# Expert routing spread by broadcast DMA through DRAM, with a second vector multiply from SBUF

## The edit

Routing weights are no longer split in two parts and spread by a matmul. They are transposed on TensorE, copied by ACT to 16 rows, stored to a DRAM buffer (`routes`), and loaded back by SyncE as a broadcast: two DMAs per expert pair, each 64 rows x 512 tokens, into a ring of eight SBUF tiles. The second multiply on DVE reads that ring and the first product, both in SBUF. The layer norm of the expert stage goes from DVE to ACT (with a shift made on POOL). All remainders of the hidden values are now made on POOL, one step later in its program. Routing arithmetic for the next pass is at n = 0 to 3 (before: 3, 4, 6, 7). In the last body of attention, layer norm, transposes and logits of the first passes come earlier, weight preparation is interleaved with it, and part of the output projection stands ahead of the last probability transposes.

```diff
+            def load_spread(quad, n):
+                for a in range(2):
+                    sp.dma_start(ring[a * MID:(a + 1) * MID, n, :],
+                                 routes[bass.ds(quad, 1), 2 * n + a, :].to_broadcast([MID, QT])
+                                 ).then_inc(spread_in[n], 16)
+            def quad_body(quad, first):
+                route_ready(quad + 1)
+                for n in range(8):
+                    if n == 6 and not first:
+                        store_out(quad - 1)
+                    sp.wait_ge(scaled, 8 * quad + n + 1)
+                    load_spread(quad + 1, n)
...
             def quad_body(quad, first, ahead):
                 for n in range(BLOCKS):
+                    if n > 0:
+                        hid_low(quad, n - 1)
...
+                    if n == BLOCKS - 1:
+                        hid_low(quad, n)
+                        if ahead:
+                            x2_low(quad + 2)
...
+                    if last and s == 3:
+                        pe.wait_ge(attn_copied, group - 1)
+                        add_heads(1 - parity, range(8 * r, 8 * r + 8))
...
-            def spread(quad, n):
-                q = n % 2
-                if n == 0:
-                    pe.wait_ge(route_copied, quad + 1)
-                    pe.wait_ge(sel_made, 1)
-                    at_least(pe, prod_made, BLOCKS * quad)
-                nc.tensor.matmul(spread_bank[q][:], sel[:, n, :], route_t, start=True, stop=True
-                                 ).then_inc(up_done, 1)
...
+            def layer_norm2(quad, into):
+                act.wait_ge(rstd2_made, 2 * quad + 2)
...
+            def route_out(quad):        
                 act.wait_ge(route_turned, quad + 1)
-                copy(route_t, src[:]).then_inc(route_copied, 1)
+                at_least(act, route_stored, 16 * quad)
+                copy(route_t, route_bank[0:EXPERTS, :]).then_inc(route_copied, 1)
+                act.wait_ge(route_copied, quad + 1)
+                act.dma_start(routes[bass.ds(quad, 1)].rearrange("q e t -> (q e) t"), route_t).then_inc(route_stored, 16)
...
             def product(quad, n):
                 dve.wait_ge(silu_made, step_no + 1)
...
                     nc.vector.tensor_tensor(hid[:, place(n)], up_bank[n % 2][:], sg[:, n % 3], ALU.mult
                                             ).then_inc(prod_made, 1)
+                    dve.wait_ge(spread_in[n], 32 * (quad + 1))
                     dve.wait_ge(prod_made, step_no + 1)
-                    nc.vector.tensor_tensor(hid[:, place(n)], spread_bank[n % 2][:], hid[:, place(n)], ALU.mult
-                                            ).then_inc(hid_made, 1)
+                    nc.vector.tensor_tensor(hid[:, place(n)], hid[:, place(n)], ring[:, n, :], ALU.mult
+                                            ).then_inc(scaled, 1)
...
-                    if n == 3 and not last:
-                        fix_logits(quad + 1, misc)
-                    if n == 4 and not last:
-                        pick_experts(quad + 1)
-                    if n == 6 and not last:
-                        mark_experts(quad + 1)
-                    if n == 7 and not last:
-                        split_route(quad + 1)
+                    if n == 0 and ahead >= 1:
+                        fix_logits(quad + 1, x2_bank)
+                    if n == 1 and ahead >= 1:
+                        pick_experts(quad + 1)
+                    if n == 2 and ahead >= 1:
+                        mark_experts(quad + 1)
+                    if n == 3 and ahead >= 1:
+                        split_route(quad + 1)
```

More of the change, by code:

```diff
@@ L32, in xattn_moe_kernel @@
 def xattn_moe_kernel(nc, x, xt_in, ctx_in, ctx_t_in, mask, Wq, Wk, Wv, Wo_t, bo, gate_t, w_gate, w_up, w_down,
-                     ws_down, out):
+                     ws_down, routes, out):
     PAIRS = x.shape[1]
@@ L262, in _, with route_ready, store_out @@
             sp.dma_start(wd_raw[0:MID, 1024:1152], ws_down).then_inc(ffn_in, 16)
-            with sp.Fori(0, QUADS) as quad:
+            def route_ready(quad):
+                sp.wait_ge(route_stored, 16 * (quad + 1))
+            def load_spread(quad, n):
[3 more added lines that the diff above has]
+                                 ).then_inc(spread_in[n], 16)
+            def store_out(quad):
                 sp.wait_ge(out_made, quad + 1)
                 sp.dma_start(out[:, bass.ds(4 * quad, 4), :], out_sb).then_inc(out_stored, 16)
+            def quad_body(quad, first):
[5 more added lines that the diff above has]
+                    load_spread(quad + 1, n)
+            sp.wait_ge(ffn_lo_made, 4)
+            route_ready(0)
+            for n in range(8):
+                load_spread(0, n)
+            quad_body(0, True)
+            with sp.Fori(1, QUADS - 1) as quad:
+                quad_body(quad, False)
+            store_out(QUADS - 2)
+            store_out(QUADS - 1)
             sp.wait_ge(out_stored, 16 * QUADS)
@@ L359, in body @@
                     late = last and s >= 1
+                    if last and s == 1:
+                        split_ctx(group + 1, 1 - parity, i + parity)
                     if not (last and s == 3):
@@ L362, in body @@
                         shift(pair + 1, (s + 1) % 2, halves)
+                        if last and s == 1:
+                            weight_low(0)
+                        if last and s == 2:
+                            weight_low(2)
                         normalise(pair + 1, (s + 1) % 2, halves)
+                        if last and s == 1:
+                            weight_low(1)
                     if r == 0 and not last:
@@ L367, in body, with weight_low @@
                         deviations(i + 1)
-                    if r == 1 and not first:
+                    if last and s == 3:
+                        pool.wait_ge(scores_done, 2 * PAIRS)
+                        nc.gpsimd.memset(route_fill, 0.0).then_inc(route_filled, 1)
+                    if r == 1 and not first and not last:
                         deviation2(group - 2)
-                    if r == 1 and not (last and parity == 1):
+                    if r == 1 and not last:
                         split_ctx(group + 1, 1 - parity, i + parity)
[L372 to L386, removed]
+                    if last and s == 3:
+                        weight_low(3)
+            def weight_low(k):
+                hi, lo, raw = ffn_parts[k]
+                pool.wait_ge(ffn_hi_made, k + 1)
+                nc.gpsimd.tensor_tensor(lo, raw, hi, ALU.subtract).then_inc(ffn_lo_made, 1)
             body(0, True, False)
@@ L413, in hid_low, with quad_body @@
                                         ALU.subtract).then_inc(hid_lo_made, 1)
[L415 to L424, removed]
-            x2_low(0)
[L426 to L431, removed]
+            def quad_body(quad, first, ahead):
+                for n in range(BLOCKS):
+                    if n > 0:
+                        hid_low(quad, n - 1)
+                    if n in (3, 4, 5, 6) and first:
+                        deviation2(GROUPS - 7 + n)
+                    if n == BLOCKS - 1:
+                        hid_low(quad, n)
+                        if ahead:
+                            x2_low(quad + 2)
+            x2_low(0)
+            x2_low(1)
+            quad_body(0, True, True)
+            with pool.Fori(1, QUADS - 2) as quad:
+                quad_body(quad, False, True)
+            quad_body(QUADS - 2, False, False)
+            quad_body(QUADS - 1, False, False)
         @block.tensor
@@ L617, in body @@
                         project_keys(into, j0 + 1, key_bank[1])
+                    if last and s == 2:
+                        logits(0, key_bank[0])
                     if last and s == 3:
                         pe.wait_ge(masked, 2 * PAIRS)
-                        turn_x2(0, score_bank[1])
+                        turn_x2(1, x2_bank, xn2)
+                        turn_attn(GROUPS - 2, acc[:, GT:2 * GT])
                     if r == 0 and not first:
@@ L628, in body @@
                         project_keys(into, j0 + 3, key_bank[3])
-                    if not (first and parity == 0):
+                    if not (first and parity == 0) and not (last and s == 3):
                         if r == 0:
@@ L636, in body @@
                         add_heads(1 - parity, range(8 * r, 8 * r + 8))
-                    if last and s == 3:
-                        pe.wait_ge(x2_made, GROUPS - 2)
-                        logits(0, score_bank[0])
+                    if last and s == 1:
+                        pe.wait_ge(keys_copied, 8 * GROUPS)
+                        turn_x2(0, key_bank[0], xn2_first)
                     pe.wait_ge(pt_lo_made, 2 * pair + 2)
@@ L655, in _, with gate_up @@
             body(BODIES - 1, False, True)
[L657 to L665, removed]
+            def gate_up(quad, n, ahead=True):
```

(192 more changed lines are left out.)

139 lines of the change are left out of this document (54 added, 85 removed).

## The computation

```python
x = x + attention(layernorm(x), ctx, ctx, mask, causal, Wq, Wk, Wv, Wo, bo)   # 16 heads of 64
x = x + moe(layernorm(x))

def moe(x):                                  # T = 4096, H = 128, M = 64, E = 16
    shared = (silu(x @ ws_gate) * (x @ ws_up)) @ ws_down
    scores = sigmoid(x @ gate_w.T)           # T x E
    topk_w, topk_idx = top_k(scores, 2)
    topk_w = topk_w / (topk_w.sum(-1) + 1e-20) * 2.5
    route = zeros(T, E).at[arange(T), topk_idx].set(topk_w)
    g = einsum('th,ehm->etm', x, w_gate)     # every expert for every token
    u = einsum('th,ehm->etm', x, w_up)
    eo = einsum('etm,emh->eth', silu(g) * u, w_down)
    return einsum('te,eth->th', route, eo) + shared
```

## Where the time went without the edit

| what | us |
|---|---|
| time, median of 3 runs (lowest, highest) | 564.86 (564.54, 565.03) |
| profiled execution: its own time | 563.87 |
| profiled execution: span | 562.0 |
| busy over the span: PE, DVE, ACT, POOL | 529.4, 454.1, 327.0, 319.0 |
| 442 to 464 us (expert stage), busy of 22 us: PE, DVE, ACT, POOL | 20.95, 17.72, 11.31, 11.61 |
| from the first add of a pass's result (410.5) to the sixth (528.0), per pass | 23.5 |
| PE in the expert stage, waiting for the routing's remainder before its transpose, 6 times | 6.7 |
| layer norm of the expert stage on DVE (L1089), 395 to 562 us, 23 instructions | 8.7 |
| 345 to 350 and 350 to 355 us: PE busy of 5 us; granted clock | 0.78, 5.00; 0.79, 0.52 |
| DMA over the span | 16.62 MB, 29 GB/s |

### Its profile

The page is one execution under the profiler, slowest core; times in us unless marked ns, Lnnn a source line. Parts: engine busy times, 40 slices in busy tenths (PEclk is TensorE's granted clock), DMA queues, the critical chain, the costliest instruction groups (busy, mean ns, idle before and its releaser), DMA issues.

```text
span 562.0 us, 11119 instructions
## 1 busy us (share of the span) xinstructions
PE 529.4 (94%) x3388; PEld 420.3 (75%) x3388; DVE 454.1 (81%) x1062; ACT 327.0 (58%) x599; POOL 319.0 (57%) x314
## 2 busy tenths in 40 slices
PE   7989999999999999999999984898999999999996
PEld 4767787887887887877878854786878777787774
DVE  5699887887888878878878888669797797977865
ACT  2657666666656756756666654534645546455463
POOL 2646657647647656656666644635645556455551
PEclk9999999999999999999999998799999999999999
DMA  8041011011001101101100300000000000000001
GB/s 256 18 149 38 2 38 39 6 33 37 17 20 37 32 5 37 37 0 37 37 0 28 119 1 1 1 1 1 0 20 0 19 19 0 19 0 19 19 0 39
DMA packets 10502, 16.62 MB, mean 30 GB/s; under 512 B 1714, under 2 KB 5874, under 8 KB 10354
## 3 DMA queue, kind: packets, MB, share of 16 engines
q1 hardware_dynamic: 9840, 15.05, 8.5%
q10 hardware_dynamic: 642, 1.32, 0.7%
HBM read 14.27 MB, written 2.10 MB: 29 GB/s over the span
## 4 chain that ended last, share of the span: by engine, by line
PE 70%; DVE 17%; issue 6%; ACT 3%; POOL 2%; DVEq 1%; DMA 1%; ACTq 0%; POOLq 0%
PE bank L438 14%; PE bank L440 14%; PE bank L439 14%; PE bank L479 9%; PE bank L499 8%; PE bank L488 5%; DVE keys L1216 4%; PE bank L691 2%; DVE picked L1193 1%; DVE r_lo L938 1%; PE bank L529 1%; PE bank L537 1%; DVE craw L1228 1%; DVE marked L1188 1%; PE bank L459 1%
## 5 line engine op out<-in xcount | busy, mean ns | idle before, releaser
L412 POOL TENSOR_TENSOR r_lo<-keys,r_hi 128x512 fp32r<-128x512 f32 (+1 forms) x69 | 89.4, 1300 | 85.4 <-ACT r_hi L767 85.4
L938 DVE TENSOR_TENSOR r_lo<-bank,r_hi 128x512 fp32r<-128x512 f32 x128 | 79.4, 682 | 35.3 <-ACT r_hi L767 35.3
L767 ACT ACTIVATE r_hi<-bank 128x512 fp32r<-128x512 f32 (+1 forms) x136 | 70.8, 602 | 63.0 <-PE bank L499 53.3
L342 POOL TENSOR_TENSOR probs<-probs,inv 128x512 f32<-128x512 f32 x62 | 64.5, 1061 | 74.8 <-DVE inv L1035 74.8
L334 POOL TENSOR_TENSOR probs<-probs,row_max 128x512 f32<-128x512 f32 x62 | 64.8, 1045 | 49.2 <-DVE row_max L1019 49.2
L438 PE MATMUL bank<-ct_hi,m_hi 128*128 128x256 f32 x256 | 76.3, 298 | 0.7 <-POOL ct_lo L315 0.7
L767 ACT ACTIVATE keys<-bank 128x512 f32<-128x512 f32 x128 | 72.7, 591 | 6.8 <-PE bank L440 4.8
L438 PE MATMUL bank<-r_hi,b_hi 128*128 128x256 f32 x256 | 73.8, 288 | 0.0
L439 PE MATMUL bank<-r_hi,b_lo 128*128 128x256 f32 x256 | 73.3, 286 | 0.0
L440 PE MATMUL bank<-r_lo,b_hi 128*128 128x256 f32 x256 | 73.1, 286 | 0.0
L440 PE MATMUL bank<-ct_lo,m_hi 128*128 128x256 f32 x256 | 72.5, 283 | 0.0
(11 more groups left out here) (139 smaller groups left out, 1284.7 us busy)
## 6 DMA issues: line engine op xcount, KB each, us to landing
craw<-in_ctx SPq DMA_DIRECT2D x32, 128.0 KB, 2.8
ctr<-in_ctx_t SPq DMA_DIRECT2D x16, 128.0 KB, 2.3
xt<-in_x_t SPq DMA_DIRECT2D x16, 128.0 KB, 2.4
out_x<-craw SPq DMA_DIRECT2D x8, 256.0 KB, 2.0
xall<-in_x SPq DMA_DIRECT2D x1, 1536.0 KB, 7.1
keys<-in_w_gate SPq DMA_DIRECT2D x1, 576.0 KB, 3.4
keys<-in_wk ACTq DMA_DIRECT2D x2, 256.0 KB, 4.7
keys<-in_wq SPq DMA_DIRECT2D x2, 256.0 KB, 4.1
```

What stands on the lines that cost most here:

```text
L342: nc.gpsimd.tensor_tensor(part, part, inv[:, 8 * half:8 * half + 8].unsqueeze(2).to_broadcast([P, 8, SEQ]), ALU.mult).then_inc(probs_made, 1)
L412: nc.gpsimd.tensor_tensor(hid_lo[0:rows, at], hid[0:rows, at], hid_hi[0:rows, at], ALU.subtract).then_inc(hid_lo_made, 1)
L767: copy = lambda dst, src: nc.scalar.activation(dst, src, ACT.Copy)
L938: sub = lambda dst, a, b: nc.vector.tensor_tensor(dst, a, b, ALU.subtract)
```

## Forecast, written ahead of the run

TensorE was taken to set the expert stage's pace, DVE second. From 564.9 us, less 14.7, 5 and 3, plus 1, came 543 us; 8 us of new TensorE stalls made 551 us, range 539 to 567 us.

## Timing with the edit

The kernel now needs 4.5% more time.

The changed kernel takes 590.49 us (median; 589.49 to 590.99), against 564.70 us (564.43 to 565.03) for the kernel before on the same chip. The ratio is 1.045 (95% interval 1.044 to 1.047): slower by 25.8 us, where 551 us was forecast.

The account below looks back on a forecast made before the run.

Parts of the forecast that it names:

- the matmuls left out save 14.7 us: Expert stage, TensorE: 64 spread matmuls go, one per expert pair and pass, at 0.23 us each, saving 14.7 us.
- Its sum without anything given back on DVE: Whole kernel: savings and the added end cost taken alone, before DVE's longer work and new stalls, give 543 us.
- Earlier routing arithmetic: Expert stage: routing work earlier in the pass recovers about 5 of 6.7 us that TensorE waited for the routing's remainder.
- The multiply waits 0.5 us on average for POOL: DVE's second multiply, both inputs in SBUF, excludes POOL's work: mean wait 0.5 us, eight multiplies adding 4 us per pass.
- about 1 us of new TensorE stalls per pass: Expert stage: fuller DVE and three steps in a row with routing arithmetic stall TensorE some 1 us per pass, 8 us in all.
- 20 us on DVE against 21 us on TensorE: Expert-stage pass: DVE was forecast to need 20 us and TensorE about 21 us.
- The rival, 570 us: Each multiply waits 1.0 us on average for POOL; DVE about 24 us, pass 24.5 us, 570 us; chance of slower 0.19.
- The hand-over from attention gains 3 us: Half of an attention group's output projection runs ahead of transposes that waited 5.75 us; taken as 3 us gained.
- the end costs 1 us: Kernel end: the last remainders go from DVE to POOL, which adds about 1 us.
- the DMAs stay hidden but for the first pass: The route's store and broadcast load have about four steps of slack and stay hidden, except in the first pass.

## Review

### Why the prediction was wrong

**The main cause.** Two things make the change slower, each by 21 to 26 us. First, the second multiply of DVE now reads both operands from SBUF and excludes POOL's subtractions: it takes 1.22 us instead of 0.69 us. Second, the routing work has new places in the pass: its arithmetic on DVE stands in steps 0 to 3, and TensorE's logits are the last thing in a pass. They wait for a copy on ACT, which stands behind ACT's copy of DVE's last multiply, and the next pass's first matmuls stand behind the logits. So DVE idles some 5 us at each start of a pass until TensorE serves it again. A pass takes 28.9 us instead of 23.5 us. With the multiply's operand in PSUM alone the kernel took 569.6 us, with the routing taken later alone 566.8 us, with both 544.1 us, against 590.5 us for the change. The first and the third leave the routing weights out of the result. How much of the second part is the logits' place and how much the arithmetic's was not run apart, so the way around through the logits is read from the trace and not shown by a run of its own.

**TensorE sets the pace, and the matmuls left out save 14.7 us.** Wrong for the changed kernel, where TensorE is busy 96.6 of 115.6 us in four steady passes; right once both obstacles are gone. Then it is busy 61.7 of 63.3 us in three passes, and a pass takes 21.1 us, 2.4 us less than before. The forecast's 14.7 us, with 5 us of waits recovered, makes 2.5 us for each of eight passes. Its sum without anything given back on DVE was 543 us, and that kernel took 544.1 us.

**Earlier routing arithmetic recovers 5 of the 6.7 us in which TensorE waited for the route.** Wrong. The six waits grew from 6.7 to 14.0 us, and one of 7.2 us came in the first pass, because TensorE takes the transpose at the fifth step (n = 4) where DVE, already late, has just made its input. Moving only that transpose two steps back removed the wait, and the time stayed at 590.3 us: the wait was a symptom.

**The multiply waits 0.5 us on average for POOL.** Right: 1.224 - 0.691 = 0.53 us. The forecast had it from two pairs of instructions. The 1.02 to 1.05 us that it gives for POOL's undisturbed multiply stand in none of the rows it names; the page before has 1.061 us as the mean of 62. The Trainium skill, "SBUF — State Buffer", sections "Who interferes with whom" and "Summary: rules for kernel authors", says that a DVE instruction with two SBUF inputs contends with a GpSimd instruction that reads SBUF, and that the one that comes second is blocked until the first is done. This trace agrees for single pairs: 0.69 us where POOL is idle, 2.11 us where POOL has two operations in a row, and 0.757 us on average once POOL's subtractions are cut to 8 columns. In the 2.11 us the multiply also sat through a POOL operation that, by the trace, started 0.26 us after it.

**This costs about 1 us of new TensorE stalls per pass, 8 us in all.** This is the step that failed. Undoing both things gave back 46.4 us: the operand cost 20.9 us in the new order, and the new places of the routing another 23.7 us, or 25.5 us when the multiply is short. The forecast compared sums of busy time, 20 us on DVE against 21 us on TensorE. Its 20 us was right (83.04 us in four passes, 20.8 us each). But it held a DVE that is nearly full to be harmless, and it did not ask which work in a pass stands behind which on the in-order engines. The old kernel shows how much hangs on that: an SBUF operand for the multiply, put there alone, took it to 1.11 us and cost only 7.1 us.

**The rival, 570 us.** It had the direction and the right engine, but blamed a wait of 1.0 us per multiply. The wait was half of that, and the loss of 25.8 us nearly five times the 5.3 us that 570 us would have meant.

**The hand-over from attention gains 3 us, the end costs 1 us, and the DMAs stay hidden but for the first pass.** The first pass starts 7.4 us earlier (353.75 instead of 361.11 us), but at the end of that pass only 2.4 us are left. In it DVE waited 3.60 us for the first broadcast load, and TensorE 7.20 us for the second route. The end grew by 0.95 us. After the first pass no multiply waits for a load, though the kernel moves 33.69 MB instead of 16.62 MB.

**The clock.** It was no term of the forecast. In the steady passes of the changed kernel the granted clock averages 0.87, against 1.00 before and with both obstacles removed. It falls after TensorE's waits: after the one of 7.20 us it was 0.50 from 380 to 385 us, the lower level of 1.2 GHz. It went back to 1.00 when the waits went. What it adds can be estimated: for the same 98 or so matmuls of a pass TensorE is busy 24.2 us in the changed kernel and 20.6 us with both obstacles removed. So some 3.6 of the 7.8 us between these two passes are slower matmuls that follow the waits, and not waits.

### What to carry to other kernels

- An operand moved from PSUM to SBUF is not free on DVE while POOL works on SBUF. Price it from the trace with pairs that overlap, and then ask where the delay lands.
- Comparing busy sums says little of a pipeline of in-order engines. Walk once around the pass boundary: if the leading engine's last work needs the follower's last result through a third engine, and its next work stands behind that, each pass pays the whole way round. Here the new places of the routing cost 25.5 us even with DVE busy only 16.3 us of a pass.
- Waits of TensorE can cost twice, once as waits and once as a lower clock behind them.
- A long wait at one instruction may only be the place where lateness is noticed. Move that instruction alone before blaming it.

### What the runs showed that had not been expected

- Two POOL operations back to back can keep a waiting DVE multiply out for both: it took 2.11 us, over the end of one and the whole 1.30 us of the next. This happened at the start of five passes. At the start of the pass after the first, the multiply got in between the same two operations and took 1.13 us. What decides it was not tested.
- The two obstacles cost 20.9 and 23.7 us apart and 46.4 us together. Sharing one path, they might have masked one another; they added up.
